# Every second one-hot of two scatter passes on ScalarE, and the two sums of a group set apart on VectorE

## The chip, the cores and the metric

The kernel runs on one core of one Trainium2 chip. The metric is the device time of one execution in microseconds (us). Three runs of the kernel before took 14686.6 to 14693.44 us, median 14692.91 us.

## The reference

Four graph layers run over one graph of 6250 nodes with 128 features and 206250 edges, each followed by a residual and a layer norm. The parts that matter here are the two sums over edges in layers 0 and 3:

```python
# layer 0: mean over the neighbours
neighbor_sum = segment_sum(x[src], dst)
h = concat([x, neighbor_sum / clip(count, 1)]) @ W.T + b
# layer 3: a message per edge, summed at its row
h = concat([x[row], x[col], edge_attr]) @ W1 + b1
h = relu(batch_norm(h))            # statistics over all edges
sums = segment_sum(h @ W2 + b2, row)
out = sums / (counts + 1) + x
```

## The kernel before

**Tiling.** Edges are sorted into buckets of 128 nodes (a tile) by destination, and once more by source. A chunk is 128 edges, one to a partition. Two chunks of one tile make a pair, four chunks make a group (GROUP = 4), and there are 428 groups in every pass. A segment sum is a matmul: a chunk's one-hot (128 edges by 128 nodes of the tile, one where the edge's node number equals the column) is the weight, the edges' 128 values are what moves, and the result in PSUM is added by VectorE to the tile's sum in SBUF.

**The two passes.** Layer 0 and layer 3 each have two passes over the groups. The change touches only the second ones, named l0b and l3b here. In both, SyncE loads a group's rows into one of eight buffers (WAVE = 8), VectorE builds the group's four one-hots with one instruction of 128x512 values into one of four buffers (RING = 4), TensorE multiplies four chunks into one of two PSUM banks, and VectorE adds two pairs to their tiles. A pair's tile number is read from a map in SBUF into registers (`load_tiles`, one TENSOR_LOAD on VectorE's queue for each group). In l3b VectorE also takes the maximum of a group's rows with a floor (`floor_hidden`) before TensorE reads them.

**The order.** `pipeline` writes each engine's order out: a list of stages with a lead. Within one step for group g it issues each stage for group g + lead, in the order of the list, and it loops over eight steps at a time (ring = WAVE), so every eighth step has the loop's branch in it. VectorE's order for a step in l0b is the one-hot of group g+3 (L1315), then the two sums of group g (L1325, with `load_tiles` ahead of them). In l3b it is the one-hot of g+3 (L1555), the floor of g+2 (L1589), then `load_tiles` and the two sums of g (L1599). The second sum of a group waits on a semaphore for the first, since both may go to the same tile.

**The waits.** TensorE's group g (L938 in l0b, L1086 in l3b) waits for its one-hot, for the sums of group g-2 (which free its PSUM bank) and in l3b for its floor. A one-hot waits until group g-4 is multiplied (its buffer is free) and until its rows or records have landed. SyncE loads group g when g-8 is multiplied; in l3b it also loads a block of records for each four groups (L583), once the one-hots that read the block's buffer before are made. ScalarE has no work in either pass: it waits for the node loop that follows.

Of the kernel before, what the change touches and what calls it, by code (L numbers as in the profile page):

```python
# [6 lines left out]
ACT = mybir.ActivationFunctionType  # L7
# [5 lines left out]
ds = bass.ds  # L13
# [4 lines left out]
FEAT = 128  # L18
# [3 lines left out]
GROUP = 4  # L22
PAIRS_OF_GROUP = GROUP // PAIR
RING = 4
WAVE = 2 * RING
# [5 lines left out]
def gnn_program(nc, x, src, dst, edge_attr, edge_type, L0_W, L0_b, L1_W_src, L1_att_src, L1_att_dst,  # L31
# [28 lines left out]
    XROW = FEAT + 1 + DREC  # L60
# [17 lines left out]
    with ExitStack() as ctx:  # L78
# [73 lines left out]
        iota = sb("iota", [P, P])  # L152
# [170 lines left out]
        def wave(i, r, more=0):  # L323

            return WAVE * i + (r + more)

        ROUNDS = GROUPS // RING

        def round_records(m):
# [2 lines left out]
        def pipeline(eng, stages, groups=GROUPS, ring=RING):  # L332

            stages = [(*stage, groups)[:3] for stage in stages]
            ahead = max(lead for _, lead, _ in stages)
            last = (groups - ahead) // ring

            def step(i, q, within=groups):  # L340
                for f, lead, n in stages:
                    g = q + lead
                    if not isinstance(i, int):
                        if n >= within:
                            f(i + g // ring if g >= ring else i, g % ring)
                    elif 0 <= ring * i + g < n:
                        f((ring * i + g) // ring, g % ring)

            def loop(i0, i1, within):
                with eng.Fori(i0, i1) as i:  # L350
                    for q in range(ring):
                        step(i, q, within)

            for s in range(-ahead, ring):
                step(s // ring, s % ring)
            short = min(n for _, _, n in stages)
            if short < groups:
                until = min((n - lead) // ring for _, lead, n in stages if n == short)
                loop(1, until, short)
                for q in range(ring):  # L360
                    step(until, q)
                loop(until + 1, last, groups)
            else:
                loop(1, last, groups)
            for s in range(last * ring, groups):
                step(s // ring, s % ring)
# [1 line left out]
        s_staged = [sem(f"records_staged{q}") for q in range(RING)]  # L368
        s_gathered = [sem(f"rows_gathered{q}") for q in range(RING)]
        p0 = Pass("l0", "hot turned hotT summed", None, gathers=False)  # L370
        p0b = Pass("l0b", "hot summed", p0, loads=0, gathers=False)
        p1a = Pass("l1a", "hot turned hotT spread weighted", p0b)
        p1b = Pass("l1b", "hot turned hotT spread used weighted scaled summed", p1a, loads=1, gathers=False)
        p2 = Pass("l2", "hot scaled used", p1b)
        p3a = Pass("l3a", "hot turned hotT summed", p2)
        p3b = Pass("l3b", "hot weighted summed", p3a, gathers=False)
        s_payload = sem("l0_payload_copied")
        s_rows = sem("l0_rows_ready")
        s_rscat = [sem(f"l0_rows_scattered{q}") for q in range(RING)]
# [55 lines left out]
        def _(sp):  # L435
# [142 lines left out]
            def load_hidden(i, r):  # L578

                if r % RING == 0:  # L580
                    if not (isinstance(i, int) and i == 0):
                        sp.wait_ge(p3b.hot, wave(i, r, -4))
                    sp.dma_start(stM[:, r // RING].rearrange("p q u k -> p (q u) k"), round_records(2 * i + r // RING)  # L583
                                 ).then_inc(s_round[r // RING], 16)
                if not (isinstance(i, int) and i == 0):
                    sp.wait_ge(p3b.summed, wave(i, r, RING + 1 - WAVE))
                sp.dma_start(hid(r), hidden[:, ds(32 * i + 4 * r, 4), :]).then_inc(s_wave[r], 16)
# [86 lines left out]
        def _(act):  # L674
            roots = [0]

            def take_root(width):
                roots[0] += 1
                act.wait_ge(s_root_in, roots[0])
                act.activation(root[:, 0:width], root[:, 0:width], ACT.Sqrt).then_inc(s_root_out, 1)  # L680
# [42 lines left out]
            def feed(nl, sources, turn=True):  # L723

                n = len(sources)

                def fetch(t2, r):

                    act.wait_ge(nl.turned if turn else nl.product, t2 * 2 + (r + 1 + (nl.turned0 if turn else nl.done0)))
                    for k, a in enumerate(sources):  # L730
                        act.activation(xs[:, r, k:k + 1, :], a[:, ds(t2 * 2 + r, 1), 0:FEAT], ACT.Copy
                                       ).then_inc(nl.fetched, 1)

                def bring_back(t2, r):
                    act.wait_ge(nl.turned, t2 * 2 + (r + 3 + nl.turned0))
                    act.wait_ge(nl.product, t2 * 2 + (r + 1 + nl.done0))
                    act.activation(xT[:, r, 0:n, :], banks[r][:, 0:n * P].rearrange("p (k f) -> p k f", k=n),
                                   ACT.Copy).then_inc(nl.copied, 1)
                act.wait_ge(nl.start, nl.start0 + 1)
                pipeline(act, [(fetch, 1)] + ([(bring_back, 0)] if turn else []), groups=TILES, ring=2)  # L740
# [33 lines left out]
            def store_coefs(i, q):  # L774
                act.wait_ge(s_rows, when(i, q, 3))
                act.dma_start(recS_dram.rearrange("(p c) k -> p c k", p=P)[:, ds(16 * i + 4 * q, 4), SREC - BASES:SREC],
                              coefs[:, q % 2]).then_inc(s_cstored[q % 2], 16)
            pipeline(act, [(take_rows, 0), (turn_back, 1), (store_coefs, 0)])
            feed(n0, [X, acc])
            take_root(TILES)  # L780
            feed(n1a, [X])
# [49 lines left out]
                act.dma_start(hidden[:, ds(32 * i + 4 * r, 4), :], wide[:, r % RING]).then_inc(s_hstored[r % RING], 16)  # L831
            pipeline(act, [(copy_hotT_records, 2), (square, 0)], ring=WAVE)
            take_root(FEAT)
            feed(n3b, [acc])
            take_root(TILES)

# [2 lines left out]
        def _(pe):  # L839
# [92 lines left out]

            def sum_rows(i, r):
                q = r % RING
                pe.wait_ge(p0b.hot, wave(i, r, 1))
                pe.wait_ge(p0b.added, 16 * i + (2 * r + 6))
                for u in range(GROUP):
                    ins = pe.matmul(pair_out(q, u // PAIR, FEAT + 1), hot[:, q, u, :], rows8[:, r, u, 0:FEAT + 1],  # L938
                                    start=(u % PAIR == 0), stop=(u % PAIR == PAIR - 1))
                ins.then_inc(p0b.summed, 1)  # L940
# [138 lines left out]

            def scatter_hidden(i, r):  # L1080
                q = r % RING
                pe.wait_ge(p3b.hot, wave(i, r, 1))
                pe.wait_ge(p3b.added, 16 * i + (2 * r + 6))
                pe.wait_ge(p3b.weighted, wave(i, r, 1))
                for u in range(GROUP):
                    ins = pe.matmul(pair_out(q, u // PAIR, FEAT), hot[:, q, u, :], hid(r)[:, u, :],  # L1086
                                    start=(u % PAIR == 0), stop=(u % PAIR == PAIR - 1))
                ins.then_inc(p3b.summed, 1)
# [7 lines left out]
        def _(dve):  # L1096
# [8 lines left out]
            def load_tiles(row, i, q):  # L1105
                _, v = nc.values_load_multi_w_load_instructions(  # L1106
                    row[0:1, ds(8 * i + 2 * q, 2)], engines=[mybir.EngineType.DVE], min_val=0,
                    max_val=BUCKETS - 1, skip_runtime_bounds_check_because="the maps hold tiles")
                return v
# [200 lines left out]

            def hot_of_rows(i, r):
                q = r % RING
                dve.wait_ge(p0b.summed, wave(i, r, 1))
                dve.wait_ge(s_wave[r], 16 * i + 16)
                dve.tensor_tensor(hot[:, q], iota4, rows8[:, r, :, XROW - 1:XROW].to_broadcast([P, GROUP, P]), ALU.is_equal  # L1315
                                  ).then_inc(p0b.hot, 1)
# [232 lines left out]
            def hot_of_round(ps, to, before, free):  # L1549
                def f(i, r):  # L1550
                    h, q = r // RING, r % RING
                    free(i, r)
                    if q == 0:
                        dve.wait_ge(s_round[h], 16 * i + (16 + 16 * before[h]))
                    dve.tensor_tensor(to[:, q], iota4, stM[:, h, q, :, 1:2].to_broadcast([P, GROUP, P]), ALU.is_equal  # L1555
                                      ).then_inc(ps.hot, 1)
                return f
# [31 lines left out]
                dve.tensor_tensor(hid(r), hid(r), over_nodes(floor_row, GROUP), ALU.max  # L1589
                                  ).then_inc(p3b.weighted, 1)  # L1590

            def add_hidden(i, r):

                tiles = load_tiles(mapS, 2 * i + r // RING, r % RING)
                dve.wait_ge(p3b.summed, wave(i, r, 5))
                for j in range(PAIRS_OF_GROUP):
                    dve.wait_ge(p3b.added, 16 * i + (2 * r + j + 8))  # L1597
                    to = acc[:, ds(tiles[j], 1), 0:FEAT]
                    dve.tensor_tensor(to, to, pair_out(r % RING, j, FEAT).unsqueeze(1), ALU.add).then_inc(p3b.added, 1)  # L1599
            pipeline(dve, [(hot_of_round(p3b, hot, ROUNDS_OF, lambda i, r: dve.wait_ge(p3b.summed, wave(i, r, 1))), 3),  # L1600
                           (floor_hidden, 2), (add_hidden, 0)], ring=WAVE)
            dve.wait_ge(p3b.added, 2 * GROUPS + 8)
            then(dve.tensor_tensor(squares, degs[:, 0:TILES, 0:1].to_broadcast([P, TILES, FEAT]), over_nodes(shift_row),
                                   ALU.mult))
# [45 lines left out]
```

## Time and profile before

| | us |
|---|---|
| median of three runs | 14692.91 |
| the profiled execution, its own time | 14663.32 |
| its span | 14661.5 |
| pass l0b (one-hot L1315, sums L1325, matmul L938) | 4492.5 to 5175 |
| pass l3b (one-hot L1555, floor L1589, sums L1599, matmul L1086) | 13719.3 to 14520 |

The core's span is the profiled execution without the 1.8 us around it. PE is TensorE's matmul, PEld its weight load, DVE VectorE, ACT ScalarE, SP SyncE; "DVEq" marks what VectorE's instruction queue does itself, such as reading a register from SBUF. "idle before <- X" tells how long an engine stood idle ahead of an instruction and what ended the idle time; "issue" is idle time in which it waited for nothing that the profile shows.

### The profile page before, as it was taken

The numbers are of one execution on the slowest core, as the hardware profiler recorded it, in microseconds if no ns is written. First come the engines' busy times: TensorE is split into PE (matmuls) and PEld (weight loads), VectorE is DVE, ScalarE is ACT, GpSimd is POOL, SyncE is SP. The second block draws the span as 40 slices with busy tenths as digits, with TensorE's granted clock in tenths as the row PEclk, the third lists the DMA queues.
The fourth block names the chain that finished last, engine by engine and source line by source line (L and its number), as shares of the span: only waits on it lengthen the run. The fifth ranks groups of instructions, "written<-read, shape, count | busy, mean of one in ns | idle before, by whom it ended". The sixth has DMA issues, their size and how long they took to land. (4 is left out here: it accounts for less than half of the span.)

```text
span 14661.5 us, 245031 instructions
## 1 busy us (share of the span) xinstructions
PE 9561.5 (65%) x57136; PEld 7507.0 (51%) x57137; DVE 7608.6 (52%) x21736; ACT 3603.6 (25%) x9953; POOL 8352.7 (57%) x8474
## 2 busy tenths in 40 slices
PE   3661006777777768888878885777777677777665
PEld 2330005666665657777767773444445444444454
DVE  7771003333336767777767775444444322222698
ACT  2000002222220021111112223777776222222000
POOL 4777777777771037777730002777775577777200
PEclk7665555555558989999999998999999999999997
DMA  3222001222226734444454441222223233333653
GB/s 105 94 105 76 7 7 48 56 56 56 57 56 144 168 72 109 109 109 109 109 88 91 90 90 36 53 53 53 53 54 40 83 105 105 105 105 105 124 149 95
DMA packets 1757927, 1219.70 MB, mean 83 GB/s; under 512 B 1066438, under 2 KB 1449660, under 8 KB 1753276
## 3 DMA queue, kind: packets, MB, share of 16 engines
q0 software_dynamic: 270720, 462.07, 13.8%
q1 hardware_dynamic: 1131788, 407.61, 12.6%
q10 hardware_dynamic: 355376, 349.53, 7.0%
q8 instruction: 17, 0.28, 0.0%
q14 instruction: 26, 0.21, 0.0%
HBM read 723.11 MB, written 487.81 MB: 83 GB/s over the span
## 5 line engine op out<-in xcount | busy, mean ns | idle before, releaser
L647 POOL DMA_INDIRECT gathered<-y_table,staged_src x1712 | 1716.2, 1002 | 2052.3 <-DMA staged_src<-rec_by_src 1523.5
L647 POOL DMA_INDIRECT gathered<-xp_table,staged_dst x1712 | 1627.2, 950 | 1386.2 <-issue 1273.3
L667 POOL DMA_INDIRECT gathered<-q_table,staged_rounds x1712 | 1683.5, 983 | 721.1 <-issue 603.5
L628 POOL DMA_INDIRECT rows_by_dst<-gathered,staged_src x1712 | 1701.2, 994 | 535.7 <-issue 484.5
L618 POOL DMA_INDIRECT rec_by_src<-staged_nat x1612 | 1606.0, 996 | 636.6 <-issue 476.7
L979 PE MATMUL bank<-ident,gathered 128*128 128x128 f32 x13696 | 1669.3, 281 | 404.1 <-DMA gathered<-xp_table,staged_dst 393.8
L979 PEld LDWEIGHTS bank<-ident,gathered 128*128 128x128 f32 x13696 | 1591.5, 194 | 470.9 <-issue 403.5
L1014 PE MATMUL bank<-wide,gathered 128*128 128x384 f32 x3424 | 1314.7, 507 | 718.5 <-DMA gathered<-y_table,staged_src 264.6
L807 ACT ACTIVATE wide<-hot,staged_src 128x128 f32<-128x128 f32 x5136 | 1591.1, 388 | 692.8 <-PE bank L1014 594.3
L1397 DVE CUSTOM_DVE_ANT_0 wide<-bank,hotT 128x256 f32<-128x256 f32 x3424 | 1247.7, 421 | 574.2 <-PE bank L979 341.7
L753 ACT ACTIVATE hotT<-bank 128x512 f32<-128x512 bf16 (+1 forms) x856 | 511.2, 597 | 2952.7 <-DVE chunk_max L1397 1798.2
L1292 DVE TENSOR_TENSOR region<-iota,staged_src 128x200 bf16<-128x200 f32 x428 | 158.3, 370 | 2072.9 <-DMA staged_src<-rec_by_src 2071.1
L1505 DVE TENSOR_TENSOR region<-region,bank 128x512 f32 x856 | 588.3, 687 | 1145.6 <-PE bank L1019 1145.4
L1565 DVE TENSOR_TENSOR wide<-bank,gathered 128x512 f32<-128x512 f32 x428 | 295.9, 691 | 1655.2 <-PE bank L1065 820.8
L1014 PEld LDWEIGHTS bank<-wide,gathered 128*128 128x128 f32 x3424 | 594.2, 194 | 1028.0 <-DVE region L1505 601.9
L913 PE MATMUL bank<-ident,hot 128*128 128x128 bf16 x1712 | 267.6, 312 | 1265.8 <-DVE hot L1294 1265.5
L1071 PE MATMUL bank<-sq,ones 128*128 128x512 f32 x856 | 491.3, 656 | 636.7 <-ACT sq L830 636.7
L927 PE MATMUL bank<-region,hotT 128*128 x3424 | 882.9, 440 | 2.9
L913 PEld LDWEIGHTS bank<-ident,hot 128*128 128x128 bf16 x1712 | 195.9, 144 | 1324.5 <-issue 1068.3
L927 PEld LDWEIGHTS bank<-region,hotT 128*128 128x128 f32 x3424 | 768.5, 329 | 13.3 <-issue 2.1
L923 PE MATMUL bank<-kind_table,region 100*128 100x8 f32 x1712 | 436.5, 366 | 447.7 <-ACT region L763 446.5
L923 PEld LDWEIGHTS bank<-kind_table,region 100*128 100x128 f32 x1712 | 396.5, 322 | 536.8 <-ACT region L763 392.1
(277 smaller groups left out, 17739.7 us busy)
## 6 DMA issues: line engine op xcount, KB each, us to landing
xp_edges<-gathered ACTq DMA_DIRECT2D x428, 264.0 KB, 2.1
gathered<-xp_edges SPq DMA_DIRECT2D x428, 264.0 KB, 2.8
region<-rows_by_dst SPq DMA_DIRECT2D x428, 262.0 KB, 3.1
rows_by_dst<-region ACTq DMA_DIRECT2D x28, 3930.0 KB
hidden<-wide ACTq DMA_DIRECT2D x428, 256.0 KB, 2.1
wide<-hidden SPq DMA_DIRECT2D x216, 256.0 KB, 2.8
gathered<-hidden SPq DMA_DIRECT2D x212, 256.0 KB, 3.1
rows_by_dst<-gathered,staged_src POOLq DMA_INDIRECT x1712
```

Source lines behind the costliest of these rows:

```text
L618: pool.indirect_dma_start(out=recS_dram, out_offset=offset(stN[:, q, u, SREC:NREC].bitcast(I32)), in_=stN[:, q, u, 0:SREC], in_offset=None ...
L628: pool.indirect_dma_start(out=rows_dram, in_=G[:, q, u, 0:XROW], in_offset=None, out_offset=offset(stS[:, q, u, DST_POS:DST_POS + 1].bitca ...
L647: pool.indirect_dma_start(out=G[:, q, u, 0:width], out_offset=None, in_=table, in_offset=offset(st[:, q, u, 0:1].bitcast(I32))).then_inc(s ...
L667: pool.indirect_dma_start(out=G[:, q, u, 0:FEAT], out_offset=None, in_=q_table, in_offset=offset(stM[:, h, q, u, 0:1].bitcast(I32))).then_ ...
L753: act.activation(hotT[:, q % 2].rearrange("p u n -> p (u n)"), turned16[q % 2] if ps is p1a else banks[4 + q % 2], ACT.Copy, scale=scale, ...
L807: ins = act.activation(wide[:, u, b, :], hot[:, q, u, :], ACT.Copy, scale=stS[:, q, u, 4 + b:5 + b])
L923: pe.matmul(banks[2 + q % 2][:, j * PAIR * BASES:(j + 1) * PAIR * BASES], kindT[:, q % 2, j * P:(j + 1) * P], kind_table[0:KINDS, :], star ...
L927: ins = pe.matmul(banks[q % 2][:, u * P:(u + 1) * P], hotT[:, q % 2, u, :], X[:, ds(tiles[u // PAIR], 1), :], start=True, stop=True)
L979: ins = pe.matmul(banks[2 * j + h // 2][:, at_:at_ + P], score.to_broadcast([P, P]), ident, start=True, stop=True)
L1014: ins = pe.matmul(to[:, 0:wide_bases], G[:, q, u, 0:FEAT], wide[:, u, 0:BASES - 1].rearrange("p b n -> p (b n)"), start=first, stop=final)
L1397: ins = dve.tensor_tensor_reduce(out=wide[:, h, 2 * j:2 * j + 2, :], in0=banks[2 * j + h // 2][:, at_:at_ + PAIR_EDGES] .rearrange("p (u n ...
L1505: dve.tensor_tensor(to, to, banks[2 * (q % 2) + j].unsqueeze(1), ALU.add).then_inc(p2.added, 1)
```

## The change

Groups with an odd number get their one-hot from ScalarE in l0b and l3b. For each of the four chunks it computes |index - column| (Abs with scale -1 and the index as bias), waits for the four, and then computes relu(1 - that) over all 512 values in place, which is 1 where index and column are equal and 0 elsewhere. VectorE skips its one-hot for these groups, TensorE waits for `used` (ScalarE) or `hot` (VectorE) by the group's parity, and the counts are of every second group (`half`). In l3b the order on VectorE is also another: first sum of g, one-hot of g+3 where that is even, second sum of g, floor of g+2.

```diff
+        def half(i, r, more=1):
+            return WAVE // 2 * i + (r // 2 + more)
...
-                        sp.wait_ge(p3b.hot, wave(i, r, -4))
+                        sp.wait_ge(p3b.hot, half(i, r, -2))
+                        sp.wait_ge(p3b.used, half(i, r, -2))
...
+            def odd_hot(ps, index, loaded):
+                def f(i, r):
+                    if r % 2 == 0:
+                        return
+                    act.wait_ge(ps.summed, wave(i, r, 1))
+                    loaded(i, r)
+                    for u in range(GROUP):
+                        ins = act.activation(hot[:, r % RING, u], iota, ACT.Abs, scale=-1.0, bias=index(r, u))
+                    ins.then_inc(ps.spread, 1)
+                    act.wait_ge(ps.spread, half(i, r))
+                    act.activation(hot[:, r % RING], hot[:, r % RING], ACT.Relu, scale=-1.0, bias=ones[:, 0:1]
+                                   ).then_inc(ps.used, 1)
+                return f
+            pipeline(act, [(odd_hot(p0b, ...), 0)], ring=WAVE)
...
+            pipeline(act, [(odd_hot(p3b, ...), 0)], ring=WAVE)
...
-                pe.wait_ge(p0b.hot, wave(i, r, 1))
+                pe.wait_ge(p0b.used if r % 2 else p0b.hot, half(i, r))
...
-                pe.wait_ge(p3b.hot, wave(i, r, 1))
+                pe.wait_ge(p3b.used if r % 2 else p3b.hot, half(i, r))
...
             def hot_of_rows(i, r):
                 q = r % RING
+                if r % 2:
+                    return
...
                     h, q = r // RING, r % RING
+                    if ps is p3b and r % 2:
+                        return
...
-            def add_hidden(i, r):
-                tiles = load_tiles(mapS, 2 * i + r // RING, r % RING)
-                dve.wait_ge(p3b.summed, wave(i, r, 5))
-                for j in range(PAIRS_OF_GROUP):
+            tiles_of = {}
+            def add_hidden(j):
+                def f(i, r):
+                    if j == 0:
+                        tiles_of[0] = load_tiles(mapS, 2 * i + r // RING, r % RING)
+                        dve.wait_ge(p3b.summed, wave(i, r, 5))
                     dve.wait_ge(p3b.added, 16 * i + (2 * r + j + 8))
-                    to = acc[:, ds(tiles[j], 1), 0:FEAT]
+                    to = acc[:, ds(tiles_of[0][j], 1), 0:FEAT]
                     dve.tensor_tensor(to, to, pair_out(...), ALU.add).then_inc(p3b.added, 1)
-            pipeline(dve, [(hot_of_round(p3b, ...), 3), (floor_hidden, 2), (add_hidden, 0)], ring=WAVE)
+                return f
+            pipeline(dve, [(add_hidden(0), 0), (hot_of_round(p3b, ...), 3),
+                           (add_hidden(1), 0), (floor_hidden, 2)], ring=WAVE)
```

## Rows read from the trace of the kernel before

**Rows 1.** The page, part 1: busy time of each engine in the whole span.
```profile
PE 9561.5 (65%) x57136; PEld 7507.0 (51%) x57137; DVE 7608.6 (52%) x21736; ACT 3603.6 (25%) x9953; POOL 8352.7 (57%) x8474
```
**Rows 2.** Busy time by stretch, l0b and then l3b; columns stand in its first row.
```profile
core 0: us, PE busy (x) PEld busy (x) DVE busy (x) ACT busy (x) POOL busy (x), PEclk, DMA share, GB/s
4492.50:5175.00 682.50, 497.01 (x3424) 415.60 (x3424) 512.72 (x1285) 0.00 (x0) 0.00 (x0) 1.00 0.70 168
13719.30:14520.00 800.70, 514.73 (x3424) 434.51 (x3424) 727.67 (x1710) 0.00 (x0) 0.00 (x0) 0.97 0.50 146
```
**Rows 3.** Groups of instructions in l0b: busy us, mean ns | idle before, releasers.
```profile
L938 PE MATMUL bank<-region,hot 128*128 128x129 f32 x3424 | 497.0, 288 | 196.5 <-DVE region L1325 183.4 <-DVE hot L1315 13.0
...
L1315 DVE TENSOR_TENSOR hot<-iota,region 128x512 f32<-128x512 f32 x428 | 293.7, 686 | 19.7 <-issue 11.1 <-DMA region<-rows_by_dst 7.2 <-PE bank L938 1.4
L1325 DVE TENSOR_TENSOR region<-region,bank 128x129 f32 x856 | 249.0, 291 | 156.9 <-issue 88.9 <-DVE region L1325 66.6 <-PE bank L938 1.2
```
**Rows 4.** Timeline of DVE in l0b: start, length, instruction, idle before it.
```profile
4801.53 0.29 DVE L1325 TENSOR_TENSOR region<-region,bank 128x129 f32 x1 [0.27 <-issue]
4801.97 0.29 DVE L1325 TENSOR_TENSOR region<-region,bank 128x129 f32 x1 [0.15 <-DVE region L1325]
4802.18 0.69 DVE L1315 TENSOR_TENSOR hot<-iota,region 128x512 f32<-128x512 f32 x1
...
4803.04 0.29 DVE L1325 TENSOR_TENSOR region<-region,bank 128x129 f32 x1 [0.18 <-issue]
```
**Rows 5.** DVE's queue in the same stretch: length, first and last start.
```profile
L1106 DVEq TENSOR_LOAD <-map_dst x1: 514/514/514, 4802.2 to 4802.2; - x1
```
**Rows 6.** Timeline of DVE in l0b at the loop's edge.
```profile
4812.36 0.29 DVE L1325 TENSOR_TENSOR region<-region,bank 128x129 f32 x1 [0.25 <-issue]
...
4814.27 0.29 DVE L1325 TENSOR_TENSOR region<-region,bank 128x129 f32 x1 [0.27 <-issue]
```
**Rows 7.** DMA in l0b: share of the engines and rate in 40 slices.
```profile
DMA  9777677767777676667777777776776777776772
GB/s 238 171 171 171 162 171 170 168 168 168 170 168 168 168 170 169 166 170 170 165 169 170 169 167 167 172 171 162 171 171 165 169 171 169 169 167 168 171 170 52
```
**Rows 8.** Groups of instructions in l3b and what lies just around it.
```profile
L1086 PE MATMUL bank<-wide,hot 128*128 128x128 f32 x1728 | 266.3, 301 | 161.3 <-DVE region L1599 150.3 <-DVE wide L1589 10.7
...
L1599 DVE TENSOR_TENSOR region<-region,bank 128x128 f32 x856 | 242.3, 283 | 67.4 <-DVE region L1599 67.4
```
**Rows 9.** Timeline of l3b, DVE and PE.
```profile
14100.31 0.29 DVE L1599 TENSOR_TENSOR region<-region,bank 128x128 f32 x1 [0.15 <-DVE region L1599]
14100.51 0.68 DVE L1555 TENSOR_TENSOR hot<-iota,staged_rounds 128x512 f32<-128x512 f32 x1
...
14101.11 0.69 DVE L1589 TENSOR_TENSOR gathered<-gathered,row_gamma 128x512 f32<-128x512 f32 x1
14101.72 0.28 DVE L1599 TENSOR_TENSOR region<-region,bank 128x128 f32 x1
14102.15 0.29 DVE L1599 TENSOR_TENSOR region<-region,bank 128x128 f32 x1 [0.15 <-DVE region L1599]
...
14102.49 1.16 PE L1086 MATMUL bank<-gathered,hot 128*128 128x128 f32 x8 [0.68 <-DVE region L1599]
```
**Rows 10.** DVE's queue in the same stretch of l3b.
```profile
L1106 DVEq TENSOR_LOAD <-map_src x1: 516/516/516, 14100.5 to 14100.5; - x1
```
**Rows 11.** The sums' first and last start, l0b and l3b.
```profile
L1325 DVE TENSOR_TENSOR region<-region,bank x856: 290/291/293, 4497.1 to 5174.7; 128x129 f32 x172
...
L1599 DVE TENSOR_TENSOR region<-region,bank x856: 275/286/290, 13721.8 to 14519.7; 128x128 f32 x172
```
**Rows 12.** Timeline of layer 2, where ACT, PE and DVE work side by side.
```profile
9499.65 2.14 ACT L807 ACTIVATE wide<-hot,staged_src 128x128 f32<-128x128 f32 x7
...
9500.14 0.61 PE L1019 MATMUL bank<-sq,gathered 128*128 128x128 f32 x4
...
9500.99 0.69 DVE L1505 TENSOR_TENSOR region<-region,bank 128x512 f32 x1 [1.05 <-PE bank L1019]
...
9501.60 0.68 DVE L1510 TENSOR_TENSOR sq<-hot,staged_src 128x512 f32<-128x512 f32 x1
```
**Rows 13.** ACT's instructions by line: shortest, median and longest ns, first and last start.
```profile
L807 ACT ACTIVATE wide<-hot,staged_src x5136: 384/386/403, 9039.0 to 11287.8; 128x128 f32<-128x128 f32 x198
...
L830 ACT ACTIVATE sq<-wide x428: 621/630/633, 11494.1 to 13701.1; 128x512 f32<-128x512 f32 x143
...
L680 ACT ACT_TABLE_LOAD  x2: 1283/1283/1283, 5223.1 to 8875.8; - x2
```

More of the change, by code:

```diff
@@ L370, in gnn_program @@
         p0 = Pass("l0", "hot turned hotT summed", None, gathers=False)
-        p0b = Pass("l0b", "hot summed", p0, loads=0, gathers=False)
+        p0b = Pass("l0b", "hot spread used summed", p0, loads=0, gathers=False)
         p1a = Pass("l1a", "hot turned hotT spread weighted", p0b)
@@ L375, in gnn_program @@
         p3a = Pass("l3a", "hot turned hotT summed", p2)
-        p3b = Pass("l3b", "hot weighted summed", p3a, gathers=False)
+        p3b = Pass("l3b", "hot spread used weighted summed", p3a, gathers=False)
         s_payload = sem("l0_payload_copied")
@@ L778, in _ @@
             pipeline(act, [(take_rows, 0), (turn_back, 1), (store_coefs, 0)])
+            def odd_hot(ps, index, loaded):
[11 more added lines that the diff above has]
+                return f
+            pipeline(act, [(odd_hot(p0b, lambda r, u: rows8[:, r, u, XROW - 1:XROW],
+                                    lambda i, r: act.wait_ge(s_wave[r], 16 * i + 16)), 0)], ring=WAVE)
             feed(n0, [X, acc])
@@ L833, in _ @@
             take_root(FEAT)
+            pipeline(act, [(odd_hot(p3b, lambda r, u: stM[:, r // RING, r % RING, u, 1:2],
+                                    lambda i, r: act.wait_ge(s_round[r // RING], 16 * i + (16 + 16 * ROUNDS_OF[r // RING]))
+                                    ), 0)], ring=WAVE)
             feed(n3b, [acc])
@@ L1590, in floor_hidden @@
                                   ).then_inc(p3b.weighted, 1)
-            def add_hidden(i, r):
-                tiles = load_tiles(mapS, 2 * i + r // RING, r % RING)
-                dve.wait_ge(p3b.summed, wave(i, r, 5))
-                for j in range(PAIRS_OF_GROUP):
+            tiles_of = {}
[4 more added lines that the diff above has]
+                        dve.wait_ge(p3b.summed, wave(i, r, 5))
                     dve.wait_ge(p3b.added, 16 * i + (2 * r + j + 8))
-                    to = acc[:, ds(tiles[j], 1), 0:FEAT]
+                    to = acc[:, ds(tiles_of[0][j], 1), 0:FEAT]
                     dve.tensor_tensor(to, to, pair_out(r % RING, j, FEAT).unsqueeze(1), ALU.add).then_inc(p3b.added, 1)
-            pipeline(dve, [(hot_of_round(p3b, hot, ROUNDS_OF, lambda i, r: dve.wait_ge(p3b.summed, wave(i, r, 1))), 3),
-                           (floor_hidden, 2), (add_hidden, 0)], ring=WAVE)
+                return f
+            pipeline(dve, [(add_hidden(0), 0),
+                           (hot_of_round(p3b, hot, ROUNDS_OF, lambda i, r: dve.wait_ge(p3b.summed, wave(i, r, 1))), 3),
+                           (add_hidden(1), 0), (floor_hidden, 2)], ring=WAVE)
             dve.wait_ge(p3b.added, 2 * GROUPS + 8)
```

## The prediction

> **What bounds the kernel now.** I read the page's first part first: no engine is busy for more than 65% of the span, so the whole gives no answer and the two touched passes must be read alone [rows 1]. The busy times by stretch come next: l0b is 682.5 us of the span and l3b 800.7 us, together a tenth. ScalarE does nothing in either, VectorE is busy for 75% of l0b (512.7) and 91% of l3b (727.7), TensorE for 73% and 64%, at a granted clock of 1.00 and 0.97, which is its upper level of 2.4 GHz [rows 2].
>
> The groups of instructions then say who waits. In both passes nearly all of TensorE's idle time ends with VectorE's sums (183 of 196 us in l0b, 150 of 161 on one half of l3b's groups), almost none with a DMA [rows 3, 8]. So VectorE's order sets the pace. The timelines say what VectorE's time consists of, and here the passes differ.
>
> In l3b the engine is full. Its starts are 0.20 us after a sum, 0.60 us after a one-hot or a floor (the printed lengths 0.29 and 0.68 overlap the next start), and 0.43 us between a group's two sums, since the second waits for the first: 0.60 + 0.60 + 0.43 + 0.20 = 1.84 us a group [rows 9]. With the loop's edges the mean is (14519.7 - 13721.8) / 427 = 1.87 [rows 11].
>
> In l0b it isn't full. A step of 1.51 us has 0.44 between the sums, 0.21 up to the one-hot, and then 0.86 up to the next sum although a one-hot blocks the engine for 0.60; the idle time is marked "issue" (88.9 us in total) [rows 3, 4]. The queue's own work fills it: the tile numbers' TENSOR_LOAD starts at 4802.2, as the one-hot does, takes 0.51, and with the register work behind it the next sum starts 0.84 us after the load's start [rows 4, 5]. So a step of l0b is set by the chain second sum, load of the tiles, first sum; the one-hot lies beside that chain. The mean is (5174.7 - 4497.1) / 427 = 1.59, and the step with the loop's edge takes 1.91 [rows 6, 11].
>
> **Part 1, l0b.** 214 one-hots leave VectorE. The engine's time for them, 214 x 0.60 = 129 us, is not what is gained, since the tile load takes just as long without them. From second sum to load are 0.23 us now (4801.97 to 4802.2), partly the queue's own steps for the one-hot and its wait. Without the one-hot that can shrink to no less than 0 (the queue goes in order) and may not shrink at all: 0 to 0.23 us a step, 0 to 49 us. In l3b a load starts 0.19 after the sum with two large instructions issued between [rows 9, 10], so most is fixed; I take half, 0.12 us: 214 x 0.12 = 26 us gained. New period of two groups: 3.17 - 0.12 = 3.05 us. Nothing else is late: TensorE needs 4 x 0.288 = 1.15 us a group [rows 3], and the DMA moved 238 GB/s in the first slice against about 169 after it, so the loads have room [rows 7].
>
> **Part 2, ScalarE's side.** It makes a one-hot for every second group: four instructions of 128x128, whose starts lie (2.14 - 0.39) / 6 = 0.29 apart, the last taking 0.39 [rows 12, 13]; a handoff to itself, for which I take VectorE's 0.15 of the same kind [rows 4]; and one of 128x512, 0.63 by the Square [rows 13]. That is 3 x 0.29 + 0.39 + 0.15 + 0.63 = 2.04 us per two groups. Abs and Relu are not in the trace; the bounds from the nearest rows are 1.8 us (the overlap taken off) and 2.9 us (four of 0.39, a handoff of 0.24, and 0.15 of issue ahead of each of the six steps). All lie below the 3.05. It may start when group g-4 is multiplied, so it has four groups less one matmul, some 4.9 us, before TensorE needs it. Cost on the path: nothing; the cover is ScalarE's idle time, and it would be gone above 3.05 us. Side by side with ScalarE, VectorE's large instructions in layer 2 still take 0.68 to 0.69 and start 0.60 to 0.61 apart, so I charge nothing for contention [rows 12].
>
> The Trainium skill speaks against such a move: "ScalarE: Activation LUTs", section "Rules for kernel authors", has relu and the like on VectorE, as the cheaper engine per element. The rows agree on the price (2.04 us against 0.60), but by the rule the pass would have to be bound by the sum of engine time; by it alone the edit would lose 214 x 1.44 = 308 us a pass, and on an engine that stands idle it loses nothing.
>
> **Part 3, l3b.** Steps of an odd g keep a one-hot (of the even g+3). Their new order is first sum, one-hot, second sum, floor: 0.20 + 0.60 + 0.20 + 0.60 = 1.61 us, as the one-hot now covers the second sum's wait. Against 1.84 that is 0.23 gained: 214 x 0.23 = 49 us. Steps of an even g have no one-hot: 0.43 + 0.20 + 0.60 = 1.24 us of engine, but the tile load can't start before the second sum is issued. It starts 0.19 after it, and the first sum comes 0.84 later [rows 4, 5, 9, 10]: 0.43 + 0.19 + 0.84 = 1.46. Gained 0.38: 214 x 0.38 = 81 us.
>
> The floor has moved behind the sums and becomes late for TensorE. From the second sum of odd g: floor starts 0.20 later, takes 0.68, TensorE starts 0.05 later (14102.44 to 14102.49), takes 1.16 [rows 9], and a sum starts 0.24 after the matmul's end (9500.75 to 9500.99) [rows 12]: 2.33 us. VectorE would be back for that sum after 0.81 + 1.46 = 2.27. So about 0.06 us every second step is lost, 13 us; bounds 0 and, if each handoff in it takes 0.2 longer, 0.46 a pair or 98 us. The loop's edge and its wider register work stay in view where no engine work hides them: 5 us. SyncE's extra wait, for ScalarE's one-hots before it reloads the records, has the loads of later groups queued behind it, but these run eight groups ahead. ScalarE's 2.04 us is below the 3.13 us pair. Sum: 49 + 81 - 13 - 5 = 112 us gained; per group 1.87 - 0.26 = 1.61 us.
>
> **The sum.** 26 + 112 = 138 us. The profiled execution took 14663.3 us itself (span 14661.5), so 14525 us. The runs' median is 29.6 us above that execution, so 14692.9 - 138 = 14555 us.
>
> **The rivals.**
> - *Engine time decides.* If the queue ran its tile load ahead, each removed one-hot would give its 0.60, and each covered handoff 0.23: 428 x 0.60 + 214 x 0.23 = 306 us, 14387. A half-way case (the load of an even step in l3b starting with the first sum's issue, no loss to the floor) is 26 + 49 + 128 = 203 us, 14490. Against it stands l0b's load, which never starts before the second sum.
> - *The floor on TensorE's path costs its upper bound.* 49 + 81 - 98 - 5 = 27 us in l3b and 0 to 26 in l0b, so 27 to 53, some 14650. For it: every link of the chain is new in this order. Against: the links have rows.
> - *ScalarE is the bound, slower than before.* If Abs and Relu needed different tables, two loads of 1.28 us would stand in each one-hot [rows 13]: 2.04 + 2.57 = 4.61 us per two groups, 214 x 4.61 = 987 us a pass, so +304 in l0b and +186 in l3b, 15183. It decides from 3.17 us in l0b and 3.74 in l3b. Against it: Square and Copy ran after the last table load for Sqrt at 8875.8 with no further load [rows 13]. The skill's "ScalarE: Activation LUTs", section "Table sets: the hidden batching unit", says that relu and abs are in every set, so by it no load comes; no row shows these two.
> - *No change.* ScalarE's records or buffers come late (between 2.9 and 3.7 us a pair), TensorE waits for them, and within 0.2% nothing moves: 14690.
>
> **How the numbers follow.** Forecast 0.66, engine time or half-way 0.14, floor at its bound 0.11, ScalarE slower 0.04, no change 0.05. A measurement of this kernel can tell about 0.2% (29 us) from no change. Faster by more: 0.66 + 0.14 and nearly all of 0.11, 0.90; within: 0.06; slower: 0.04. The range takes the forecast with its bounds (l0b 0 to 49, l3b 27 to 130) and the half-way case up to about 190 us gained, and leaves the full engine time, no change and the slow case out: 14505 to 14640.
>
> **What would show it.** Right: in l0b the even steps shorten only to about 1.4 us, "issue" before L1325 grows far beyond 88.9 us, and the pass takes about 656 us. In l3b a pair of steps takes 3.1 us, the pass about 689 us, the handoff idle before L1599 halves, and "issue" or the matmul L1086 appears before it. ScalarE shows 214 x 5 instructions in each pass and no new table load, and TensorE waits for it hardly ever. Wrong: TensorE's idle time ends with ScalarE's Relu, VectorE's 0.60 grows, or l0b loses over 50 us.

## The result and the profile after

| | before | after |
|---|---|---|
| median of the runs, same chip | 14691.67 us | 14565.28 us |
| the profiled execution | 14663.32 us | 14565.0 us |
| l0b, first sum to last | 677.6 us | 659.8 us |
| l3b, first sum to last | 797.9 us | 691.0 us |

The kernel is faster by 0.85%, ratio 0.9915 (95% interval 0.9903 to 0.9927): 126.4 us by the medians. The two passes account for 17.8 + 106.9 = 124.7 us of it. The two profiled executions lie only 98 us apart, since that of before was 28 us below its own median; so I compare passes inside the traces and medians outside them.

The first and last start of the sums, which answer to [rows 11], from the trace after:

```profile
L1351 DVE TENSOR_TENSOR region<-region,bank x856: 290/291/294, 4506.7 to 5166.5; 128x129 f32 x172
...
L1630 DVE TENSOR_TENSOR region<-region,bank x856: 279/287/291, 13724.9 to 14415.9; 128x128 f32 x172
```

The groups of instructions after, l0b first (busy us, mean ns | idle before, releasers):

```profile
L962 PE MATMUL bank<-region,hot 128*128 128x129 f32 x3424 | 497.9, 289 | 176.6 <-DVE region L1351 162.9 <-DVE hot L1341 13.3
...
L792 ACT ACTIVATE hot<-iota,region 128x128 f32<-128x128 f32 x856 | 273.5, 390 | 235.3 <-PE bank L962 222.5 <-DMA region<-rows_by_dst 12.8
L1351 DVE TENSOR_TENSOR region<-region,bank 128x129 f32 x856 | 249.5, 291 | 279.4 <-DVE region L1351 172.0 <-issue 105.0 <-PE bank L962 2.5
L795 ACT ACTIVATE hot<-hot,ones 128x512 f32<-128x512 f32 x214 | 154.4, 722 | 6.9
```

and l3b:

```profile
L1110 PE MATMUL bank<-wide,hot 128*128 128x128 f32 x1728 | 251.3, 289 | 115.5 <-DVE wide L1617 110.2 <-ACT hot L795 0.8
...
L1630 DVE TENSOR_TENSOR region<-region,bank 128x128 f32 x856 | 243.9, 285 | 93.5 <-PE bank L1110 37.1 <-DVE region L1630 33.7 <-issue 22.6
```

Three things are to be seen. In l0b VectorE lost 146 us of work by the printed lengths (128 us at the 0.60 us for which one blocks the engine), and its idle time before the sums grew from 156.9 [rows 3] to 279.4 us: most of the work taken away came back as idle time. ScalarE waits for TensorE (222.5 us), and TensorE waits for ScalarE hardly ever: one weight load of l0b for 0.4 us, one matmul of l3b for 0.8 us. And in l3b TensorE no longer waits for the sums, as in [rows 8], but for the floor (L1617), and the sums wait for TensorE (37.1 us), which they never did before.

The sums of an odd group and of the even one behind it in l0b after, against [rows 4]:

```profile
4805.30 0.29 DVE L1351 TENSOR_TENSOR region<-region,bank 128x129 f32 x1 [0.26 <-issue]
4805.74 0.29 DVE L1351 TENSOR_TENSOR region<-region,bank 128x129 f32 x1 [0.15 <-DVE region L1351]
4806.70 0.29 DVE L1351 TENSOR_TENSOR region<-region,bank 128x129 f32 x1 [0.67 <-DVE region L1351]
4807.14 0.29 DVE L1351 TENSOR_TENSOR region<-region,bank 128x129 f32 x1 [0.15 <-DVE region L1351]
```

With nothing between them, second sum and next first sum are 0.96 us apart, against 1.07 with a one-hot between. The profile puts that wait down to the sum before; it is the tile load, which starts at 4805.9:

```profile
L1130 DVEq TENSOR_LOAD <-map_dst x1: 507/507/507, 4805.9 to 4805.9; - x1
```

In l3b the timeline after shows the loop that sets it, against [rows 9]:

```profile
14001.62 0.29 DVE L1630 TENSOR_TENSOR region<-region,bank 128x128 f32 x1 [0.21 <-PE bank L1110]
14001.82 0.68 DVE L1583 TENSOR_TENSOR hot<-iota,staged_rounds 128x512 f32<-128x512 f32 x1
14002.43 0.28 DVE L1630 TENSOR_TENSOR region<-region,bank 128x128 f32 x1
14002.62 0.68 DVE L1617 TENSOR_TENSOR gathered<-gathered,row_gamma 128x512 f32<-128x512 f32 x1
...
14003.36 1.84 PE L1110 MATMUL bank<-gathered,hot 128*128 128x128 f32 x11 [0.75 <-DVE gathered L1617]
...
14004.76 0.29 DVE L1630 TENSOR_TENSOR region<-region,bank 128x128 f32 x1 [0.21 <-PE bank L1110]
```

Second sum at 14002.43, floor to 14003.30, matmul from 14003.36 (1.16 us for the group), first sum at 14004.76: 2.33 us, and 0.81 from a first to a second sum make a pair of 3.14.

### The profile page after: what moved, and what is told of

It reads as the page before. It is cut to its first block and busy times, and to the rows that moved or that the text cites. A ratio compares the mean times of both kernels' runs of the same rounds, so it can differ in the third digit from the quotient of the medians.

```text
span 14563.0 us, 247480 instructions
## 1 busy us (share of the span) xinstructions
PE 9563.9 (66%) x57136; PEld 7497.8 (51%) x57137; DVE 7355.5 (51%) x21308; ACT 4457.7 (31%) x12093; POOL 8360.3 (57%) x8474
## 5 line engine op out<-in xcount | busy, mean ns | idle before, releaser
L839 ACT ACTIVATE hotT<-bank 128x512 f32<-128x512 f32 x428 | 255.6, 597 | 1691.5 <-PE bank L1076 1691.5
```

## The experiments

The kernel before was run beside each batch, with medians of 14678.4 (e1 to e4), 14673.7 (e5 to e8) and 14633.3 us (e9, e11, e12). These differ more between batches than some effects, so a time is compared only with its own batch's kernel before, and the passes by their traces. A pass is given as first sum to last. In l3b an even or odd step is meant to run from the first sum of an even or odd group to the next group's first; step times are medians. Passes whose code an experiment leaves alone still came out up to 6 us apart (l3b in e1 802.5 against 797.9, in e5 684.7 against 691.0), all of it in steps at or next to the loop's edge; a difference of a whole pass below that says nothing.

**e1, l0b alone.** The changed kernel with its l3b edits undone.

```diff
-        p3b = Pass("l3b", "hot spread used weighted summed", ...)
+        p3b = Pass("l3b", "hot weighted summed", ...)
-            pipeline(act, [(odd_hot(p3b, ...), 0)], ring=WAVE)
```

> Only l0b has its odd one-hots on ScalarE; l3b is the kernel before's. Theory (the queue's tile load sets l0b): the pass shortens by about 18 us (677.6 to 660 between first and last sum), as the changed kernel's did, and l3b stays at 798 us; 14674 us. Rival (VectorE's engine time sets it): 129 us less, 14563 us.

Measured: l0b 659.1 us (18.4 less), the kernel 14661.4 against 14678.4, ratio 0.9989 (0.9979 to 0.9999). The rival's 129 us are out.

**e2, the order alone in l3b.**

```diff
-            pipeline(dve, [(hot_of_round(p3b, ...), 3), (floor_hidden, 2), (add_hidden, 0)], ring=WAVE)
+            pipeline(dve, [(add_hidden(0), 0), (hot_of_round(p3b, ...), 3),
+                           (add_hidden(1), 0), (floor_hidden, 2)], ring=WAVE)
```

> Only VectorE's order in l3b is the new one (first sum, one-hot, second sum, floor); every one-hot stays on VectorE, in both passes. Theory: each step is 0.20 + 0.60 + 0.20 + 0.60 = 1.61 us instead of 1.84, so l3b takes some 698 us instead of 798 and the kernel 14593 us: the order alone brings nearly all that the whole change brings in l3b (107 us). Rival (the one-hots on ScalarE bring the gain, the order only the 49 us of its share in the prediction): 14643 us.

Measured: l3b 695.2 us, the kernel 14573.8 (104.6 less), ratio 0.9929 (0.9912 to 0.9945). The timeline of e2:

```profile
13999.99 0.28 DVE L1620 TENSOR_TENSOR region<-region,bank 128x128 f32 x1
14000.19 0.68 DVE L1607 TENSOR_TENSOR wide<-wide,row_gamma 128x512 f32<-128x512 f32 x1
14000.79 0.29 DVE L1620 TENSOR_TENSOR region<-region,bank 128x128 f32 x1
14001.00 0.68 DVE L1573 TENSOR_TENSOR hot<-iota,staged_rounds 128x512 f32<-128x512 f32 x1
14001.60 0.28 DVE L1620 TENSOR_TENSOR region<-region,bank 128x128 f32 x1
```

No idle time is left in it: 1.61 us a step. Setting the sums apart, with a large instruction behind each, gives 102.7 of the 106.9 us of l3b; ScalarE's half of the one-hots adds 4.2, which is within what unchanged code varies by. Step by step it gives 0.07 us in three of four even steps (1.54 against 1.61) and takes 0.09 back in the step with the loop's edge (1.85 against 1.76).

**e3, ScalarE alone in l3b, old order.**

```diff
             pipeline(dve, [(hot_of_round(p3b, ...), 3), (floor_hidden, 2), (add_hidden(0), 0),
                            (add_hidden(1), 0)], ring=WAVE)      # every second one-hot skipped
```

> Only l3b's odd one-hots go to ScalarE; VectorE's order there is the old one (one-hot, floor, first sum, second sum), l0b is the kernel before's. Theory: a step without the one-hot is set by the queue, 0.19 + 0.84 us from a second sum to the next first sum and 0.43 between the sums, 1.46 us; the other stays 1.84. Pair 3.30, l3b about 715 us (83 less), 14609 us. Rival (engine time): 1.24 + 1.84, 129 us less, 14563 us.

Measured: l3b 720.1 us (77.8 less; steps of 1.42 to 1.43 and 1.85 us), the kernel 14598.7, ratio 0.9945 (0.9928 to 0.9961). So each half of the edit brings most of the gain by itself, and together they bring hardly more than the order: both take away the same time.

**e4, the floor three groups ahead.**

```diff
-                           (add_hidden(1), 0), (floor_hidden, 2)], ring=WAVE)
+                           (add_hidden(1), 0), (floor_hidden, 3)], ring=WAVE)
```

> The changed kernel with the floor made three groups ahead instead of two in l3b, so that TensorE never waits for it. Theory: a pair of steps falls from 3.148 us (the floor, matmul, sum loop) to 1.61 + 1.46 = 3.07, so l3b takes 674 to 680 us instead of 691 and the kernel about 14550 us. Rival (the floor's place costs nothing, the queue sets both steps): l3b stays at 691 us, 14565 us.

Measured: l3b 671.3 us, 19.7 less than with the change, even steps 1.42 instead of 1.54; the kernel 14527.1, ratio 0.9897 (0.9880 to 0.9913). The waits of the sums for TensorE fell from 37.1 to 1.4 us:

```profile
L1630 DVE TENSOR_TENSOR region<-region,bank 128x128 f32 x856 | 242.8, 284 | 74.7 <-DVE region L1630 34.1 <-issue 23.1 <-PE bank L1110 1.4
```

A little more was won than forecast (674 to 680), since the queue's even step is 1.42 and not 1.46.

**e5, one load for two groups in l0b.**

```diff
-                tiles = load_tiles(mapD, 2 * i + r // RING, r % RING)
+                if r % 2 == 0:
+                    rows_tiles[0] = load_tiles(mapD, 2 * i + r // RING, r % RING, 4)
+                tiles = rows_tiles[0][2 * (r % 2):2 * (r % 2) + 2]
```

> The changed kernel, but in l0b one TENSOR_LOAD brings the four tile numbers of two groups, in the even steps (which have no one-hot); odd steps load nothing. Theory (the queue's tile load sets l0b): even steps stay near 1.40 us, odd steps fall from 1.51 to 0.21 + 0.60 + 0.44 = 1.25, so a pair takes 2.65 and l0b about 600 us instead of 660; the kernel 60 us below the changed one's 14565. Rival (VectorE's engine time sets l0b since the change): the odd step holds its one-hot as before, and nothing moves, 660 us.

Measured: l0b 681.7 us, 21.9 longer than with the change; a miss in size that bears the mechanism out. Steps without a load took 1.25 us as forecast, those with one 1.82 instead of 1.40: the load of four numbers takes 0.95 us, that of two 0.51. A step with a load (4802.59 to 4804.42) and one without (to 4805.67), and below them all loads of that line over the kernel, shortest, median and longest. Most of these bring two numbers in other passes; the 214 loads of four in l0b have a median of 946 ns:

```profile
4802.59 0.28 DVE L1355 TENSOR_TENSOR region<-region,bank 128x129 f32 x1
4803.02 0.29 DVE L1355 TENSOR_TENSOR region<-region,bank 128x129 f32 x1 [0.15 <-DVE region L1355]
4804.42 0.29 DVE L1355 TENSOR_TENSOR region<-region,bank 128x129 f32 x1 [1.10 <-issue]
4804.86 0.29 DVE L1355 TENSOR_TENSOR region<-region,bank 128x129 f32 x1 [0.15 <-DVE region L1355]
4805.07 0.69 DVE L1341 TENSOR_TENSOR hot<-iota,region 128x512 f32<-128x512 f32 x1
4805.67 0.28 DVE L1355 TENSOR_TENSOR region<-region,bank 128x129 f32 x1
...
L1130 DVEq TENSOR_LOAD <-map_dst x1070: 503/508/975, 4512.5 to 8857.0; - x179
```

VectorE's engine did the same work in the same steps, and the pass followed the load, up in one step and down in the other. (The kernel took 14561.2, ratio 0.9922; l3b, whose code is unchanged, took 684.7 in this run.)

**e6 and e7, more work for ScalarE.**

```diff
                     act.wait_ge(ps.spread, half(i, r))
+                    act.activation(sq[:, 0], iota4s, ACT.Copy)                  # e6, both passes, 128x512
+                    act.activation(wide[...], iota16s, ACT.Copy)                # e7, l0b only, 128x2048
```

> The changed kernel with one more ScalarE instruction of 128x512 in each of its one-hots, in both passes, into a buffer that nobody reads then. ScalarE's work for two groups rises from 2.03 to some 2.6 us, below the pair of steps (3.09 in l0b, 3.23 in l3b). Theory (ScalarE is hidden): l0b stays at 660 and l3b at 691 us. Rival (ScalarE's one-hot already sits on TensorE's path): 214 x 0.6 = 128 us more in each.

> The changed kernel with one more ScalarE instruction of 128x2048 in each of l0b's one-hots, into a buffer that nobody reads then; l3b as changed. ScalarE's work for two groups rises to some 4.0 us, above the 3.09 us pair of l0b. Theory: ScalarE now sets l0b, 214 x 4.05 = 867 us instead of 660, so the kernel is slower than before, some 14770 us; this is the slower rival's mechanism with a price of our own. If the one-hots were made far enough ahead to hide even this, l0b stays at 660 us.

Measured, one run of each. e6: l0b 659.6, l3b 690.9 us, both as with the change; the kernel 14556.1. The added instruction moves the next by 0.53 us, so ScalarE has at least half a microsecond to spare in each pair. e7: l0b 796.6 us, 136.8 more than with the change, the kernel 14693.8 against 14673.7 of before. Now TensorE waits for ScalarE, as the waits of l0b in e7 say (us in total, times, longest):

```profile
PE bank L966 <- ACT hot L799: 345.3, 206, 1.8
```

A pair takes 3.72 us there, not 4.05 as I had it: the copy takes 1.91 us, and both instructions behind it start 0.1 before their forerunner's end. So the slower rival's mechanism is real; it was seen with a one-hot of 3.7 us and not with one of 2.5 (e6), and no run lies between.

**e8, loads under the one-hots, both passes.** One load of four numbers for two groups, in the steps with a one-hot.

```diff
-            pipeline(dve, [(hot_of_rows, 3), (add_rows, 0)], ring=WAVE)
+            pipeline(dve, [(hot_of_rows, 2), (add_rows, 0)], ring=WAVE)
...
+            pipeline(dve, [(hot_of_round(p3b, ...), 2), (floor_if(0), 2), (add_hidden(0), 0),
+                           (floor_if(1), 2), (add_hidden(1), 0)], ring=WAVE)
```

> The changed kernel with one tile load for two groups in both passes, and the one-hots that VectorE keeps made two groups ahead instead of three, so that they fall into the steps with the load and cover it. In l3b the order is one-hot, floor, first sum, second sum in even steps and first sum, floor, second sum in odd ones. Theory: in l0b VectorE needs 2.16 us for two groups, and TensorE's 2 x 1.16 becomes the bound: 214 x 2.4 + edges, about 530 us instead of 660. In l3b VectorE's engine time is the bound, 1.84 + 1.00 = 2.84 us for two groups, about 618 us instead of 691. The kernel 200 us below the changed one, 14365 us. Rivals: the DMA can't bring 262 KB in 1.2 us (it moved 238 GB/s at most so far), l0b stays near 580; or ScalarE's 2.03 us and its handoffs set the pair at 2.5 or above.

Measured: l0b 638.6, l3b 672.0 us; the kernel 14507.4, ratio 0.9887 (0.9871 to 0.9904). Better than the change, but 109 and 54 us short in the passes. From l3b in e8, VectorE alone:

```profile
14001.61 0.29 DVE L1635 TENSOR_TENSOR region<-region,bank 128x128 f32 x1 [0.15 <-DVE region L1635]
14001.81 0.69 DVE L1621 TENSOR_TENSOR gathered<-gathered,row_gamma 128x512 f32<-128x512 f32 x1
14002.41 0.28 DVE L1635 TENSOR_TENSOR region<-region,bank 128x128 f32 x1
14002.61 0.68 DVE L1587 TENSOR_TENSOR hot<-iota,staged_rounds 128x512 f32<-128x512 f32 x1
14003.21 0.69 DVE L1621 TENSOR_TENSOR wide<-wide,row_gamma 128x512 f32<-128x512 f32 x1
14003.82 0.28 DVE L1635 TENSOR_TENSOR region<-region,bank 128x128 f32 x1
14004.25 0.29 DVE L1635 TENSOR_TENSOR region<-region,bank 128x128 f32 x1 [0.16 <-DVE region L1635]
14004.69 0.29 DVE L1635 TENSOR_TENSOR region<-region,bank 128x128 f32 x1 [0.15 <-DVE region L1635]
```

In l3b the long load isn't the cause. The step with it has no idle time and takes the 2.21 us of its work; but the next group's first sum waits for this one's second (14004.25 to 14004.69), 0.44 us where the forecast had 0.20, and 214 x 0.24 = 51 us of the 54. In l0b that handoff stands as well, and the load of 0.95 us comes on top of it: 0.22 from second sum to load, 0.95, and 0.33 to the sum make 1.50 us, of which the one-hot covers 0.60.

**e9, order and floor ahead, no ScalarE.** The edits of e2 and e4 together.

```diff
+            pipeline(dve, [(add_hidden(0), 0), (hot_of_round(p3b, ...), 3),
+                           (add_hidden(1), 0), (floor_hidden, 3)], ring=WAVE)
```

> All one-hots on VectorE in both passes, l3b in the new order and with the floor three groups ahead. Theory: VectorE's engine time, 1.61 us a group, sets l3b without ScalarE, and TensorE had already been in time, so l3b stays at 695 us as with the order alone; the floor's lead is worth its 20 us only together with ScalarE's one-hots, and these are then worth 695 - 671 = 24 us. Rival: the floor's lead is worth 20 us by itself, 675 us.

Measured, one run: l3b 690.5 us, 4.6 less than e2 and so the same by this measure; the kernel 14530.6 against 14633.3. With e4's 671.3, ScalarE's one-hots are worth 19 us in l3b once the floor is early, and 4 us at most where it isn't.

**e11, the load between the sums.**

```diff
+            def load_next(row):
+                def f(i, r):
+                    if r < WAVE - 1:
+                        tiles_of[(r + 1) % 2] = load_tiles(row, 2 * i + (r + 1) // RING, (r + 1) % RING)
...
+            pipeline(dve, [(add_one(p0b, mapD, 0, FEAT + 1), 0), (hot_of_rows, 3), (load_next(mapD), 0),
+                           (add_one(p0b, mapD, 1, FEAT + 1), 0)], ring=WAVE)
...
+            pipeline(dve, [(add_one(p3b, mapS, 0, FEAT), 0), (floor_hidden, 3), (load_next(mapS), 0),
+                           (add_one(p3b, mapS, 1, FEAT), 0), (hot_of_round(p3b, ...), 3)], ring=WAVE)
```

In the lists, `add_one(..., 0, ...)` is the first sum and `add_one(..., 1, ...)` the second.

> The changed kernel, but the tiles of the next group are loaded between a group's two sums (at the loop's edge the first group's ahead of its first sum), where the queue waits for the first sum anyway. l0b: first sum, one-hot of g+3, load, second sum; l3b: first sum, floor of g+3, load, second sum, one-hot of g+3. Theory: the queue needs some 0.85 us from first to second sum and 0.25 on to the next, 1.10 a step, so TensorE's 1.16 sets l0b: about 535 us instead of 660. In l3b steps of 1.10 and 1.65 us alternate, about 621 us instead of 691. The kernel 195 us below the changed one. Rival: the DMA or ScalarE's 2.03 us with its handoffs holds l0b at 580 us or more.

Measured: l0b 622.7, l3b 658.8 us; the kernel 14437.4 against 14633.3, ratio 0.9866 (0.9849 to 0.9882), the fastest here. l0b is still 88 us above its forecast, l3b 38. Neither the DMA nor ScalarE is the cause in l0b: VectorE's one-hots wait 1.6 us for a DMA in the whole pass, and TensorE's weight loads 0.4 us for ScalarE. The timeline of l0b in e11:

```profile
4803.09 0.29 DVE L1354 TENSOR_TENSOR region<-region,bank 128x129 f32 x1 [0.15 <-DVE region L1354]
4803.95 0.29 DVE L1354 TENSOR_TENSOR region<-region,bank 128x129 f32 x1 [0.57 <-DVE region L1354]
...
4804.40 0.29 DVE L1354 TENSOR_TENSOR region<-region,bank 128x129 f32 x1 [0.15 <-DVE region L1354]
4804.60 0.68 DVE L1341 TENSOR_TENSOR hot<-iota,region 128x512 f32<-128x512 f32 x1
4805.37 0.29 DVE L1354 TENSOR_TENSOR region<-region,bank 128x129 f32 x1
```

From second to next first sum are 0.45 and not 0.25, since the next group's first sum waits for this one's second in the same way. I had left that wait out; 0.2 us in seven of eight steps are some 75 us over the 1.10 of the queue, or some 55 over TensorE's 1.16, by which the forecast went. From first to second sum are 0.86 us as forecast only where no one-hot lies between (4803.09 to 4803.95); with one (but not at the loop's edge, where nothing is loaded), and behind that edge, they are 0.97 to 1.11, some 38 us.

**e12, as e11 with all of l0b's one-hots on VectorE.**

```diff
-            pipeline(act, [(odd_hot(p0b, ...), 0)], ring=WAVE)
-                if r % 2:
-                    return
```

> As e11_load_between_sums, with every one-hot of l0b on VectorE again. Theory: the one-hot (0.60) lies beside the tile load (0.51 and its register work) between the two sums, so VectorE's engine would allow 0.20 + 0.60 + 0.20 = 1.00 us and the queue 1.10, and l0b takes the same as with ScalarE, within 15 us. Rival: ScalarE's one-hots are worth VectorE's engine time in l0b once the load is out of the way, 214 x 0.6 = 128 us.

Measured: l0b 642.3 us, 19.6 more than e11; the kernel 14455.5, ratio 0.9878 (0.9862 to 0.9895). Slightly over the 15 us allowed, far from the rival's 128: the even groups, which now have a one-hot between their sums too, take 0.97 to 1.07 us from first to second sum instead of 0.87 to 0.98. All of l0b on VectorE with the load moved (642) is faster than the change (660).

## Why the prediction was right

**Which resource sets l0b.** The reading was that the tile load blocks the chain from second to first sum and that 129 us of engine time would come back as idle. That is shown three times: by the change itself (122.5 us more idle time before the sums), by e5, where the steps followed the load up and down, and by e12, where the one-hots cost 20 and not 128 us once the load is elsewhere. So the rival that took engine time to decide is out with its 14387 us, and its half-way case, which gave l3b's steps without a one-hot 0.60 us each, with 14490: with the old order such a step shortened by 0.42 (e3). The rival that nothing moves is out by the interval of the ratio.

**The term of l0b, 26 us, measured 17.8.** The shorter steps are as forecast: 0.12 off 1.51 gives 1.39, and the trace after has 1.40 and 1.38. The place is right as well: from second sum to load are 0.12 us now instead of 0.23, while the load (0.51) and the time from its end to the sum (0.33) stayed. But the size was luck in part: half of a range from 0 to 0.23 was taken, without a row that spoke for the half. What was missed is the step behind the loop's edge, which has its one-hot still and grew from 1.51 to 1.64 us. All of it lies between second sum and load, 0.35 us instead of 0.23, where the queue's entry of the one-hot's line is now an ALU_OP of 40 ns and was an EVENT_SEMAPHORE of 21; why the program has the longer form there is open. 54 x 0.12 = 6.6 us, most of the difference.

**ScalarE hidden, 2.04 us a pair.** Measured 1.28 + 0.03 + 0.72 = 2.03, as the timeline of l0b after has it:

```profile
4800.84 1.28 ACT L792 ACTIVATE hot<-iota,region 128x128 f32<-128x128 f32 x4 [0.92 <-PE bank L962]
4802.15 0.72 ACT L795 ACTIVATE hot<-hot,ones 128x512 f32<-128x512 f32 x1
```

Two errors cancelled: the handoff is 0.03 and not 0.15, and Relu with a bias column takes 0.72 where the Square took 0.63. e6 shows that neither would have mattered. The upper bound of 2.9 us was added up wrong: its own terms, four of 0.39, 0.24, 0.63 and six of 0.15, give 3.33, which lies above the 3.05 and the 3.17 from which ScalarE was to decide. So not all bounds lay below the pair, and that the time came out hidden was less sure than stated. No table load was added: the trace after has four of 1283 ns, as the one before. That agrees with the Trainium skill's "ScalarE: Activation LUTs", section "Table sets: the hidden batching unit". The Trainium skill's "ScalarE: Activation LUTs", section "Rules for kernel authors", calls VectorE the cheaper engine for relu per element. The trace agrees in direction (0.60 against 2.03 us for a group's one-hots). The price didn't decide the time, as e6 shows; in e7, with 3.7 us, it does.

**The term of l3b, 112 us, measured 106.9.** One-hot steps 1.61 (measured 1.607), others 1.46 + 0.06 = 1.52 (measured 1.54), pair 3.13 (3.15). Inside it, the queue's even step is 1.42 without the floor's wait (e4), so the queue was charged 0.04 too much, 9 us; and the floor's wait cost 19.7 us instead of 13 (e4), since the step it was compared with was shorter. These two nearly cancel, which is luck. The 5 us left lie around the loop's edge, which was charged 5 us and cost more: the step behind it takes 1.63 us, and 54 x 0.09 = 5 us over the other even steps, and two of the four odd steps gained 0.20 us instead of 0.23. The rival that gave the floor 98 us is out.

**What the sum didn't say.** It divided l3b into 49 us for steps that keep a one-hot and 81 for those that lose one. Both hold roughly (0.235 us a step measured for the first, and for the second 0.42 without the floor's wait and 0.30 with it, against 0.38 and 0.32), but a reader would take the 81 for ScalarE's. e2 shows that the order alone would have given these steps 0.23 us each as well; of the 0.19 that is left for ScalarE the floor's wait eats 0.12. The prediction asked what the two edits give together and never what each gives without the other; that was to be had from the same rows, 1.61 us for every step.

**What was said to show it.** "Issue" before the sums of l0b was to grow far beyond 88.9 us; it grew to 105.0 only, and the growth stands under the sum before (66.6 to 172.0). The label names the last semaphore that came, not what the queue did since. The other signs came as told: l0b 660 and l3b 691 us, the handoff's idle time before l3b's sums halved from 67.4 to 33.7 us, and L1110 appeared there.

**The sum.** 138 us forecast, 126.4 measured, 14555 against 14565 us; the passes fell short by 8 us in l0b and 5 in l3b.

## What to carry to other kernels

When an engine shows idle time marked "issue" or "waited for itself", lay its queue's own instructions beside its timeline before taking work off it: what shrinks is only what isn't covered by them. Before moving work to another engine, try setting dependent instructions apart on the same one (in l3b that alone gave 103 of 107 us), and try to move the queue's load between two instructions that wait for each other (e12: l0b 642 us without ScalarE, against the change's 660). And a stage that is moved behind its consumer's other releases is a new link in a loop: add that loop up (here 2.33 us against the 2.23 that VectorE takes without it, 0.81 + 1.42) and give the stage one group more of lead.

## What the runs showed of the hardware that was not expected

- Reading two map values into VectorE's registers takes 0.51 us and reading four 0.95 us: some 0.22 us a value and little fixed, so a wider load saves almost nothing (e5, e8).
- A ScalarE instruction that waits for the one before it starts 0.03 us after its end, while VectorE's second sum starts 0.15 us after the first's end. In VectorE's case an entry of the queue, of 0.07 us, carries the wait and stands between the two; whether that is the whole reason no run tests.
- Relu with a bias column, 128x512 in SBUF, takes 722 ns (706 in e6, where it follows the copy at once), Square and Copy without one 630.
- The same kernel's median moved between 14633 and 14692 us from batch to batch (the lowest on another chip than e1 to e8), while the steps of l0b away from the loop's edge stayed within 0.01 us; effects under 0.4% were only to be seen against the batch's own kernel before, or in the passes.
